# Swapped key order for half of the head pairs, and expert weights split between a transfer and a copy

**Profile.** One profiled execution on the slowest core, in us unless ns is written; L12 is line 12 of the kernel. 1 busy time (PEld: TensorE's weight loads), 2 busy tenths in 40 slices (PEclk: granted clock), 3 DMA queues, 4 the chain that ended last, 5 costly groups with the idle time before them and its releaser, 6 DMA issues.

```text
span 1377.4 us, 45758 instructions
## 1 busy us (share of the span) xinstructions
PE 1224.5 (89%) x12992; PEld 1058.8 (77%) x12993; DVE 1139.3 (83%) x4099; ACT 988.8 (72%) x3346; POOL 875.8 (64%) x1179
## 2 busy tenths in 40 slices
PE   5899999999999999999999999653999997999996
PEld 4677777777777777777777777543898987899986
DVE  6679998889889888988998898655887876888875
ACT  2898888888888888888888888632454554455553
POOL 5236766665766567666666666665666765676765
PEclk9999999999999999999999999976999999999998
DMA  5240111110111011111101110116899998899994
GB/s 177 102 161 30 51 35 41 47 45 33 46 43 43 33 48 44 40 33 50 49 33 41 47 45 31 48 63 209 300 334 326 338 319 273 295 336 339 337 335 166
DMA packets 95041, 184.62 MB, mean 134 GB/s; under 512 B 18236, under 2 KB 42500, under 8 KB 94852
## 3 DMA queue, kind: packets, MB, share of 16 engines
q1 hardware_dynamic: 54404, 63.45, 15.4%
q10 hardware_dynamic: 20736, 75.80, 14.6%
q0 software_dynamic: 19840, 44.62, 9.2%
HBM read 46.45 MB, written 53.18 MB: 72 GB/s over the span
## 4 chain that ended last, share of the span: by engine, by line
PE 35%; ACT 18%; issue 15%; DVE 12%; DMA 9%; POOL 8%; SPq 1%; ACTq 1%; POOLq 0%; DVEq 0%
ACT probs L717 10%; PE ps L1281 7%; PE ps L1294 6%; DMA v<-xs 4%; ACT v L709 4%; PE ps L1334 3%; PE ps L1264 3%; PE ps L1172 3%; PE ps L1269 3%; ACT qT L700 3%; PE ps L1173 2%; PE ps L1174 2%; POOL xs L597 2%; POOL residual L572 1%; DMA out_h<-probs,v 1%
## 5 line engine op out<-in xcount | busy, mean ns | idle before, releaser
L717 ACT ACTIVATE probs<-masked,neg_max 128x128 f32<-128x128 f32 (+1 forms) x1024 | 371.1, 367 | 16.3 <-DVE neg_max L899 16.0
L597 POOL DMA_INDIRECT xs<-normed,row x256 | 257.9, 1007 | 74.0 <-issue 72.1
L558 POOL TENSOR_TENSOR probs<-probs,inv_sums 128x384 f32<-128x384 f32 x128 | 106.9, 835 | 205.1 <-DVE inv_sums L846 204.2
L1172 PE MATMUL ps<-xT_hi,w_now 128*128 128x256 f32 x576 | 178.8, 310 | 19.1 <-issue 10.9
L717 ACT ACTIVATION_READ_ACCUMULATOR probs<-masked,neg_max 128x1 f32 x1024 | 194.7, 190 | 0.0
L676 ACT ACTIVATE masked<-ps,w_now 128x256 f32<-128x256 f32 x288 | 121.0, 471 | 72.8 <-PE ps L1174 62.7
L1091 DVE SCALAR_TENSOR_TENSOR probsT<-ps,w_now,masked 128x256 f32<-128x256 f32 x288 | 126.0, 479 | 46.6 <-PE ps L1174 30.9
L1173 PE MATMUL ps<-xT_lo,w_now 128*128 128x256 f32 x576 | 162.7, 283 | 0.0
L1174 PE MATMUL ps<-xT_hi,w_now 128*128 128x256 f32 x576 | 162.6, 282 | 0.0
L1281 PE MATMUL ps<-probsT,v 128*64 128x128 f32 x2048 | 141.8, 280 | 20.1 <-DVE probsT L904 18.5
L1334 PE MATMUL ps<-w,probsT 128*128 x1152 | 152.6, 275 | 4.1 <-DVE probsT L1091 3.0
(11 more groups left out here) (213 smaller groups left out, 3221.0 us busy)
## 6 DMA issues: line engine op xcount, KB each, us to landing
w_now<-w_parts ACTq DMA_DIRECT2D x144, 514.0 KB
v<-xs SPq DMA_DIRECT2D x102, 260.0 KB
kT<-xs SPq DMA_DIRECT2D x34, 260.0 KB
xs<-pad_rows SPq DMA_DIRECT2D x16, 520.0 KB, 2.9
normed<-h SPq DMA_DIRECT2D x32, 256.0 KB, 2.6
xs<-normed,row POOLq DMA_INDIRECT x256, 2.3
w_parts<-in_w SPq DMA_DIRECT2D x1, 2048.0 KB, 9.6
xs<-probs,v POOLq DMA_INDIRECT x108
```

Of the source, the lines that this page charges most:

```text
L597: pool.indirect_dma_start((xs[0], xs_parts)[k], bass.IndirectOffsetOnAxis(ap=row[par][:, k, j:j + 1].bitcast(U32), axis=0), normed2[par][: ...
L717: ins = nc.scalar.activation(probs_p[par][:, half, slots[n]], masked_p[par][:, half, slots[n]], ACT.Exp, bias=neg_max[par][:, half, n:n + ...
L1172: T.matmul(dst, w_hi_, x_hi_, start=True, stop=False)
```

**Old kernel.**

| what | before |
|---|---|
| median time | 1378.83 us |
| profiled execution, its time | 1379.16 us |
| its span | 1377.4 us |
| PE busy | 1224.5 us (89%) |
| VectorE busy | 1139.3 us (83%) |
| ScalarE busy | 988.8 us (72%) |
| GpSimd busy | 875.8 us (64%) |
| DMA moved | 184.62 MB |
| weights ring `w_now<-w_parts`, transfers | 144 of 514.0 KB |

**Task.**

```python
h = tok_embedding(x)                                  # position + nesting + segment, times W
q, k, v = layernorm(h) @ wq + bq, ... @ wk + bk, ... @ wv + bv
weights = softmax(mask(q / 8 @ k.T))                  # 128 x 128 per head, lower triangle
h = h + (weights @ v) @ wo + bo
x = layernorm(h)
top_val, top_idx = top_k(x @ router_w.T + router_b, 2)
cw = softmax(top_val)                                 # on the two chosen experts
h1, h2 = split(x @ fc1_w[e].T + fc1_b[e])             # 256 + 256
h = h + sum over the two experts of cw * ((silu(h1) * h2) @ fc2_w[e].T + fc2_b[e])
```

**Modification.** In odd head pairs the keys are made in swapped order (high half first), from normalised rows of which the low half is stored a second time behind the high half. The packed weights of two pairs then stand so that three full 128 x 128 turnings per half replace four, the copies of the turned weights carry 384 columns in place of 512, and the mixing of low queries uses 64 keys. The value product is made in two halves, one for the even and one for the odd pairs. In the expert stage the high part and the bias of the weights come by a transfer that SyncE issues, and the low part by a ScalarE copy; a second packed table gives SyncE the expert numbers.

```diff
-W1ROW = 2 * FC1 + 4
+HIGH = FC1 + 4
+W1ROW = HIGH + FC1
+LHL = S + HQ
-        xT_hi = [sb(f"xT_hi{i}", [D, GB * S], F32R) for i in range(2)]
+        xT_hi = [sb(f"xT_hi{i}", [D, GB, LHL], F32R) for i in range(2)]
...
+        pair_at = (1, 3, 0, 2)
+        mixed = ps[:].rearrange("p b c -> p (b c)")[:, MIX * 512 - S:MIX * 512 + PACK].rearrange("p (h n q) -> p h n q", h=2, q=HQ)
...
+            def high_weights(n, j, e):      # SyncE
+                sp.wait_ge(actT_ready, LEAD + 2 * (n - WBUFS + 1))
+                carry_wait(sp)
+                sp.dma_start(w1_now[j % WBUFS][:, 0:HIGH].bitcast(F32), w1_parts[:, bass.ds(e, 1), 0:HIGH].bitcast(F32).rearrange("p a c -> p (a c)")).then_inc(w1_in[j % WBUFS], 16)
...
+            def turn(k, i):
+                experts = sp.value_load(table_s[0:1, bass.ds(i, 1)], min_val=0, max_val=EXPERTS ** XBUFS - 1)
+                for j in range(XBUFS):
+                    load_rows(k, i, j)
+                    high_weights(XBUFS * i + j - 1, (j - 1) % XBUFS, (experts >> (3 * j)) & (EXPERTS - 1))
...
                 act.wait_ge(actT_ready, LEAD + 2 * (n - WBUFS + 1))
                 carry_wait(act)
-                act.dma_start(w1_now[j % WBUFS][:].bitcast(F32), w1_parts[:, bass.ds(e, 1)].bitcast(F32).rearrange("p a c -> p (a c)")).then_inc(w1_in[j % WBUFS], 16)
+                nc.scalar.copy(w1_now[j % WBUFS][:, HIGH:W1ROW], w1_parts[:, bass.ds(e, 1), HIGH:W1ROW].bitcast(F32).rearrange("p a c -> p (a c)")).then_inc(low_ready, 1)
...
-                    nc.scalar.copy(xT_hi[par][:], ps[:, bank_of("normT", G, opening)]).then_inc(xhi_ready, 1)
+                    nc.scalar.copy(xT_hi[par][:, :, 0:S], turned_x)
+                    nc.scalar.copy(xT_hi[par][:, :, S:LHL], turned_x[:, :, 0:HQ]).then_inc(xhi_ready, 1)
...
-                    nc.scalar.copy(probsT[:, 0:4], ps[:, PROBST]).then_inc(pTa_ready, 1)
+                    nc.scalar.copy(probsT_p[:, 0], ps[:, PROBST, 0:PACK]).then_inc(pTa_ready, 1)
...
-                    V.tensor_copy(probsT[:, 4:8], ps[:, PROBST + 1].rearrange("p (n k) -> p n k", n=4)).then_inc(pTb_ready, 1)
+                    V.tensor_copy(probsT_p[:, 1], ps[:, PROBST + 1, 0:PACK]).then_inc(pTb_ready, 1)
...
+            def turn_packed(par, e):
+                for n in range(3):
+                    ins = T.transpose(ps[:, PROBST + e, n * S:(n + 1) * S], probs_p[par][:, e, (2 - n) * S:(3 - n) * S], ident[:])
+                return ins
...
-                    three(ps[:, KEY], w_hi[:, 1, cols], w_lo[:, 1, cols], xT_hi[par][:], xT_lo[par][:]).then_inc(qk_full, 1)
+                    order = slice(HQ, LHL) if pair % 2 else slice(0, S)
+                    three(ps[:, KEY], w_hi[:, 1, cols], w_lo[:, 1, cols], xT_hi[par][:, :, order], xT_lo[par][:, :, order]).then_inc(qk_full, 1)
...
-                    three(ps[:, VALUE], xT_hi[par][:, cols], xT_lo[par][:, cols], w_hi[:, 2], w_lo[:, 2]).then_inc(v_full, 1)
+                    for n in range(2):
+                        order = slice(n * HQ, n * HQ + S)
+                        ins = three(dst[:, n], xT_hi[par][:, j, order], xT_lo[par][:, j, order], wide_hi[:, n], wide_lo[:, n])
+                    ins.then_inc(v_full, 1)
...
-                    for n in range(4):
-                        ins = T.transpose(turned(0, n), probs_p[par][:, 0, slots[n]], ident[:])
-                    ins.then_inc(pTa_full, 1)
+                    turn_packed(par, 0).then_inc(pTa_full, 1)
                     pe.wait_ge(scaled1, LEAD + b + 1)
                     pe.wait_ge(pTb_ready, LEAD + b)
+                    pe.wait_ge(mixT_ready, LEAD + b)
...
-                    for pair in range(PAIRS):
+                    for at, pair in enumerate(pair_at):
                         for e in range(2):
-                            head = 2 * pair + e
-                            ins = T.matmul(ps[e * HD:(e + 1) * HD, MIX, pair * S:(pair + 1) * S], v[gp][:, j, head * HD:(head + 1) * HD],
-                                           probsT[:, e * PAIRS + pair], start=True, stop=True)
+                            head, cols = 2 * pair + e, (2 - pair % 2) * S + pair // 2 * HQ
+                            T.matmul(mixed[e * HD:(e + 1) * HD, 1, at], v[gp][:, j, head * HD:(head + 1) * HD],
+                                           probsT_p[:, e, cols:cols + HQ], start=True, stop=True)
+                    for c in range(2):
+                        for n in range(2):
+                            rows = slice(n * HQ, (n + 1) * HQ)
+                            for e in range(2):
+                                head = 2 * (2 * c + n) + e
+                                ins = T.matmul(mixed[e * HD:(e + 1) * HD, 0, pair_at.index(2 * c + n)], v[gp][rows, j, head * HD:(head + 1) * HD],
+                                         probsT_p[rows, e, c * HQ:(c + 1) * HQ], start=True, stop=True)
                     ins.then_inc(mix_full, 1)
...
                 pe.wait_ge(w1_in[j % WBUFS], LEAD + 16 * (XBUFS // WBUFS * i + j // WBUFS + 1))
+                pe.wait_ge(low_ready, LEAD + n + 1)
```

More of the change, by code:

```diff
@@ L202, in build @@
         normed = sb("normed", [S, GB, D])
-        xT_hi = [sb(f"xT_hi{i}", [D, GB * S], F32R) for i in range(2)]
-        xT_lo = [sb(f"xT_lo{i}", [D, GB * S], F32R) for i in range(2)]
+        xT_hi = [sb(f"xT_hi{i}", [D, GB, LHL], F32R) for i in range(2)]
+        xT_lo = [sb(f"xT_lo{i}", [D, GB, LHL], F32R) for i in range(2)]
         qT = [sb(f"qT{i}", [128, PAIRS, GB * S]) for i in range(2)]
@@ L238, in build @@
         probsT = sb("probsT", [S, HEADS, S])
+        probsT_p = probsT[:].rearrange("p n k -> p (n k)")[:, 0:2 * PACK].rearrange("p (e c) -> p e c", e=2)
         mixedT = sb("mixedT", [128, PAIRS, S])
+        pair_at = (1, 3, 0, 2)
         h2 = [sb(f"h2_{i}", [S, GB, D2]) for i in range(2)]
@@ L263, in build @@
         tiles_end = sb("tiles_end", [1, EXPERTS]); passed = masked[0][0:1].rearrange("p a b -> p (a b)")[:, 0:PH * EXPERTS].rearrange("p (t e) -> p t e", e=EXPERTS)
-        tab_zero = sb("tab_zero", [1, EXPERTS]); tab_e = sb("tab_e", [1, TOPK, PH]); tab_e7 = sb("tab_e7", [1, TOPK * PH + XBUFS]); powers = sb("powers", [1, XBUFS]); tab_p = sb("tab_p", [1, TOPK * PH // XBUFS, XBUFS]); tab_p1 = sb("tab_p1", [1, TOPK * PH // XBUFS]); table_p = sb("table_p", [1, TOPK * PH // XBUFS], I32); tab_b = sb("tab_b", [1, PH])
+        tab_zero = sb("tab_zero", [1, EXPERTS]); tab_e = sb("tab_e", [1, TOPK, PH]); tab_e7 = sb("tab_e7", [1, TOPK * PH + XBUFS]); powers = sb("powers", [1, XBUFS]); tab_p = sb("tab_p", [1, TOPK * PH // XBUFS, XBUFS]); tab_p1 = sb("tab_p1", [1, TOPK * PH // XBUFS]); table_p = sb("table_p", [1, TOPK * PH // XBUFS], I32); table_s = sb("table_s", [1, TOPK * PH // XBUFS], I32); tab_b = sb("tab_b", [1, PH])
         block_row = sb("block_row", [1, PH]); ends_f = sb("ends_f", [1, TOPK, EXPERTS + 1]); tiles_9 = sb("tiles_9", [1, TOPK, EXPERTS + 1])
@@ L276, in build @@
         w1_now = [sb(f"w1_now{i}", [D, W1ROW], F32R) for i in range(WBUFS)]
-        b1_now = [w1_now[i][:, 2 * FC1:W1ROW].bitcast(F32) for i in range(WBUFS)]
+        b1_now = [w1_now[i][:, FC1:HIGH].bitcast(F32) for i in range(WBUFS)]
         pad_rows = sb("pad_rows", [S, 2, 2, ROW])
@@ L282, in build @@
              for t in (*probs, masked[0]) for m in range(HEADS * S // ROW)][0:XBUFS]
-        x3_hi = [xT_hi[0][:, 0:BLK], xT_hi[1][:, 0:BLK]]; x3_lo = [xT_lo[0][:, 0:BLK], xT_lo[1][:, 0:BLK]]
+        x3_hi, x3_lo = [[t[:].rearrange("p j c -> p (j c)")[:, 0:BLK] for t in x] for x in (xT_hi, xT_lo)]
         gate = [masked[1][:, 4 * i:4 * i + 4].rearrange("p (a b) s -> p a (b s)", a=2) for i in range(2)]
@@ L325, in build @@
         filled_start = led_sem("filled_start"); ends_ready = led_sem("ends_ready")
-        table_own = led_sem("table_own"); table_ready = led_sem("table_ready"); packs_ready = led_sem("packs_ready")
+        table_own = led_sem("table_own"); table_ready = led_sem("table_ready"); packs_ready = led_sem("packs_ready"); experts_ready = led_sem("experts_ready"); low_ready = led_sem("low_ready")
         xt_in = [led_sem(f"xt_in{i}") for i in range(XBUFS)]
@@ L335, in build @@
         silu_in = led_sem("silu_in")
-        s_w1 = sem("s_w1"); s_w2 = sem("s_w2"); s_b1 = sem("s_b1"); s_w1hi = sem("s_w1hi"); s_w1lo = sem("s_w1lo"); s_wrT = sem("s_wrT"); s_psz = sem("s_psz"); b2_ready = led_sem("b2_ready"); based = led_sem("based")
+        s_w1 = sem("s_w1"); s_w2 = sem("s_w2"); s_b1 = sem("s_b1"); s_w1hi = sem("s_w1hi"); s_w1lo = sem("s_w1lo"); s_wrT = sem("s_wrT"); b2_ready = led_sem("b2_ready"); based = led_sem("based")
         s_zero = sem("s_zero"); wait_carried = sem("wait_carried"); s_trash = sem("s_trash")
@@ L422, in load_rows, with expert_at @@
                 sp.dma_start(xt[j], xs[k][bass.ds(first, BLK)].rearrange("(p r) c -> p r c", r=2)).then_inc(xt_in[j], 16)
+            def high_weights(n, j, e):
+                sp.wait_ge(actT_ready, LEAD + 2 * (n - WBUFS + 1))
+                carry_wait(sp)
```

(98 more changed lines are left out.)

**Outcome.** The kernel now needs 1.4% more time.

The changed kernel takes 1398.76 us (median of 10 runs, 1388.18 to 1409.13) against 1378.09 us for the kernel before (1372.92 to 1383.27): a ratio of 1.0135, 95% interval 1.0095 to 1.0174. Ratios and their intervals here are quotients of means over executions in the faster of the chip's two states, so this one differs a little from the quotient of the medians, 1.0150. The kernel became slower by somewhat over 1%. The profiled execution took 1417.25 us, more than any run of the comparison, so its trace shows the loss somewhat enlarged.

What follows compares the result with a forecast made beforehand. It took TensorE as tightest in the attention stage (664.67 of 700 us busy) and DMA engines 0.95 busy in the expert stage; gains of 25 and 30 us, together 55, gave 1324 us, range 1292 to 1356 us.

Steps and rivals of the forecast that it cites:

- its two gains: Whole kernel: 25 us counted in the attention stage and 30 us in the expert stage, together 55 us.
- ways to a slower end: Whole kernel: the strongest was longer mixing and value product plus delayed expert blocks, about 1395 us; chance of slower 0.07.
- doubled weight loads: Attention stage, slower end: they make the 32 mixing passes and the value product 0.5 us longer; chance of slower 0.07.
- a delay by the ScalarE copy: Expert stage, same slower end: the copy of half the expert weights, about 0.6 us, delays the blocks; about 1395 us.
- the mixing: Attention stage, TensorE: 32 passes of 64 columns for 16 of 128, 1.02 us to about 0.9 us, gain 0.1 us.
- The attention stage: TensorE tightest there; net gain 0.28 us a sequence, 36 us over 128, counted as 25 us.
- The six turnings: Attention stage, TensorE: eight turnings take 0.91 us, 0.114 us each; dropping two gives 0.23 us a sequence.
- the value product: Attention stage, TensorE: six 256-column matmuls for three of 512, priced at 0.05 us more.
- a discount for the other engines: Attention stage: with the other engines near 0.9 busy, 25 us counted of the 36 us.
- The expert stage: About 257 of 925 KB a block leaves the DMA queues; blocks fall from 2.84 towards 2.6 us, 30 us counted.
- all 144 blocks: Expert stage: 0.24 us gained by each of 144 blocks, 35 us at best, counted as 30 us.

**Why the prediction was wrong.**

**The main cause.** The changed kernel lost its time where TensorE's loop over octets of eight sequences jumps back. The change makes the body of that loop longer: 2176 more matmul records and as many more weight loads, 272 instructions more in each octet. At most returns TensorE then stands 4.4 to 5.1 us ahead of the body's first scores and again 1.4 to 1.9 us within them, and afterwards runs for a while at the lower of its two clocks (1.2 GHz, 512-column matmuls 0.43 us apart for 0.23). That it waits there for instructions which have to be fetched again is read from the instruction queue, with 116 packets for 30, and from no engine or transfer being named as what ended the stops. One such return costs 8.2 us, and the trace, of an execution of 1417.25 us, has 9 of 12. With the changed kernel's loop written out, so that there is no return, it took 1344.38 us in place of 1398.76: these returns cost 54 us, and without them the change is worth 2.4%. The kernel before, 1377.19 us when measured beside these runs, took 1407.74 us when the body of its loop was merely doubled, with such a stop at each of its five returns. Length is not the whole of it: the kernel before, lengthened by the same 272 instructions an octet as waits that are long fulfilled, stopped at only 2 of 12 returns. What else decides whether a return stops stays open.

The Trainium skill states under "Runtime: NRT & Kernel Launch", section "Instruction fetch mechanics", that instructions come in blocks of 16 KiB and that a taken branch to a block outside the engine's current window of two blocks waits until that block is fetched. The trace agrees with the block size, 1.90 MB in 116 packets being 16.4 KB each, and with such a wait at a branch, since the stops stand only at returns. The page gives another size too, for TensorE 128 KiB. The kernel before has some 612 matmul records an octet (7888 in 700 us, at 6.78 us a sequence) and as many weight loads, by the page's 256 instructions a block an estimated 4.8 blocks; it returned 12 times with 30 packets in all and no stop, which speaks against a window of two blocks.

**What the prediction left out.** The step that failed is its sum: it adds up what TensorE does per sequence and per block, and puts the return of TensorE's loop at nothing, without a reason. The runs showed 54 us there, more than the 33 us that its two gains came to. Its list of ways to a slower end lacks the return as well: it named 0.5 us a sequence from doubled weight loads and a delay by the ScalarE copy (1395 us), close to the measured time by accident. Twice as many passes with their weight loads cost no TensorE time (the mixing took 0.89 us where it had taken 1.02); what they brought was a longer program.

**The attention stage: 0.28 us a sequence, 36 us, of which it counted 25.** The prices held, as TensorE's timeline of the changed kernel shows (start us, duration us, instructions):

```profile
511.10 0.28 PE L1224 MATMUL ps<-w_hi,xT_hi 128*128 128x256 f32 x1
...
511.81 0.39 PE L1224 MATMUL ps<-xT_hi,w_hi 128*128 128x512 f32 x1
...
512.99 0.85 PE L1231 MATMUL ps<-ident,probs 128*128 128x128 f32 x6
513.67 1.09 PE L1353 MATMUL ps<-w_o,mixedT 128*128 128x136 f32 x8
514.70 0.69 PE L1333 MATMUL ps<-probsT,v 128*64 128x64 f32 x16
515.31 0.46 PE L1340 MATMUL ps<-probsT,v 64*64 64x64 f32 x16
515.59 0.85 PE L1312 MATMUL ps<-kT,qT 64*64 64x128 f32 x32
```

The six turnings take 0.68 us (512.99 to 513.67) where the eight took 0.91; the mixing takes 0.89 us (514.70 to 515.59) where it took 1.02, 0.9 being predicted; the value product takes 0.71 us (511.10 to 511.81) for 0.69 (three matmuls 0.23 us apart), 0.05 more being predicted. That is 0.34 us less TensorE work a sequence, where the prediction had 0.28. It does not all arrive: with the loop written out, four sequences took 26.6 us on average (566.87 to 673.38 for 16) against 27.1 before (576.24 to 684.78), 0.13 us a sequence, and TensorE was busy 645.61 of 700 us where it had been busy 664.67. So a discount for the other engines was in place, and too small. From the kernel before with only the expert weights split between a transfer and a copy (1364.0 us) to the whole change with its loop written out (1344.38 us) are 19.6 us, against the 25 counted; the attention part alone, with its loop written out, was not run.

**The expert stage: 30 us, from blocks that fall from 2.84 to 2.6 us.** The direction was right and the size was not: the split alone, put into the kernel before, gained 13 us (1364.0 against 1377.19). Its blocks did fall, to 2.67 us where the kernel before took 2.84, from 980 to 1160 us. In its undisturbed slices TensorE works without a pause; the three slices around the change from the first to the second expert of the tokens do not gain, taken together (first with the split alone, then before; length; busy us of PE, PEld, DVE, ACT, POOL with instructions; granted clock; DMA share; GB/s):

```profile
1140.00:1160.00 20.00, 15.82 (x130) 14.83 (x129) 10.69 (x30) 11.46 (x31) 11.00 (x12) 0.97 0.58 177
1160.00:1180.00 20.00, 14.51 (x95) 14.11 (x96) 13.35 (x40) 7.68 (x20) 11.25 (x12) 0.76 0.59 179
1180.00:1200.00 20.00, 20.00 (x165) 20.00 (x165) 17.39 (x54) 14.20 (x38) 11.75 (x13) 0.93 0.76 231
...
1320.00:1340.00 20.00, 20.00 (x177) 20.00 (x176) 18.85 (x56) 15.22 (x40) 15.12 (x17) 1.00 0.85 268
```

```profile
1140.00:1160.00 20.00, 18.13 (x155) 17.71 (x154) 16.14 (x47) 10.07 (x27) 14.47 (x16) 1.00 0.90 303
1160.00:1180.00 20.00, 12.52 (x95) 12.28 (x94) 9.54 (x29) 6.41 (x19) 6.86 (x8) 0.83 0.66 206
1180.00:1200.00 20.00, 18.32 (x153) 17.50 (x151) 17.62 (x55) 10.94 (x30) 14.05 (x16) 1.00 0.97 343
```

177 matmuls in 20 us are 8.05 blocks of 22, 2.49 us each. But the prediction gave all 144 blocks the gain of the steady ones, and two stretches have none of it. The start fell back: SyncE now issues four loads of weights ahead of the first rows, the first rows are turned at 950.05 us instead of 947.36, and by 980 us the stage is about 6 us behind. And from 1140 to 1200 us, around the change of expert, it does 390 matmuls where the kernel before did 403, though its steady blocks are faster. That the order of issue is what delays the start was read from the traces and not tried.

**The sum.** Against 1377.19 us before: 13 us less by the expert split, 20 us less by the attention stage, 54 us more by the returns, which makes the measured 1398, as differences along one chain of kernels must. The prediction of 1324 us had the first two terms at 55 us instead of 33, and the third not at all.

**What to carry to other kernels.**

When you have traded few large instructions for many small ones inside a loop on the device, look at the instruction queue's packets in the profile: if they grow by more than the program does, parts of the loop are being fetched again. One such return cost 8.2 us here, where the change saved about 1 us an octet in the attention stage. An idle time marked "issue" ahead of the first instructions of a loop's body, with the clock low behind it, is what this looks like. The same work with the loop written out was the faster kernel here, since instructions read straight on brought no such stop.

**What the runs showed of the hardware.**

- A return that has to wait for its instructions stopped TensorE twice in the changed kernel, 4.4 to 5.1 us ahead of the body and 1.4 to 1.9 us a little into it, and cost 8.2 us in all (2.9 to 4.5 us and 1.3 to 2.0 us in the kernel before with its body doubled). Of one 8.2 us the stops are 4.58 and 1.61 us; the other 2 us come with a lower clock. In the changed kernel's windows the granted clock, 1.00 ahead of the stop, reads 0.77 and 0.71 around it and is back at 1.00 after (length; busy us of PE, PEld, DVE, ACT, POOL with instructions; granted clock; DMA share; GB/s):

```profile
420.00:430.00 10.00, 9.34 (x133) 7.74 (x123) 8.95 (x44) 9.69 (x36) 7.77 (x10) 1.00 0.19 64
430.00:440.00 10.00, 3.77 (x62) 3.10 (x60) 3.95 (x17) 4.12 (x19) 5.73 (x11) 0.77 0.15 39
440.00:450.00 10.00, 9.80 (x115) 8.38 (x116) 6.15 (x24) 5.54 (x20) 0.12 (x1) 0.71 0.01 2
450.00:460.00 10.00, 9.52 (x120) 7.76 (x118) 9.25 (x34) 9.16 (x33) 8.32 (x10) 1.00 0.16 55
```

- Whether a return stops is not fixed: 9 of 12 in the changed kernel's trace, 2 of 12 with the body of the kernel before lengthened by waits, 5 of 5 with it doubled. The changed kernel's times spread over 21 us, those with the loop written out over 9 us in four runs, those with the doubled body, where every return of the trace stopped, over 3 us in four; that the number of stops makes this spread is likely, but only one execution has a trace.
- Waits that are already fulfilled are not free on TensorE: 34 such instructions, 68 waits, left it idle for 1.3 to 1.6 us, and four such groups lengthened four sequences from 27.1 to 31.1 us.
